# A layer with eight routed experts: rows routed in four batches inside the drain, into a region of the slot buffer for each expert

## The chip, the core and the metric

The kernel runs on one core of one Trainium2 chip. The metric is the device time of one execution in microseconds (us), from launch to the last write. Of three runs before the change the median was 661.65 us, the lowest 660.37, the highest 662.13.

## What is computed

2048 rows of 128 numbers (32 samples of 64 tokens) pass through three blocks. Each adds its result to the rows. The third block sends each row to one of eight experts:

```python
x = x + xattn(layernorm(x), ctx_1024, ...)       # 16 heads of 64, 128 context rows a sample
x = x + attn(layernorm(x), ...)                  # causal linear attention, then a gelu MLP
x = x + ffn(layernorm(x), ...)                   # ffn, cut to what matters:
    gate_logits = x @ gate_w.T + gate_b + expert_bias
    top_idx = argmax(gate_logits, axis=-1)
    for e in range(8):
        h = relu(x @ w1[e] + b1[e]);  y = h @ w2[e] + b2[e]
        out = out + (top_idx == e) * y
```

## The kernel before

**The pipeline.** The 2048 rows are 16 groups of 128. A group passes five stages, one in each of five successive steps: `xf` and `xb` (cross attention, front and back), `lf` and `lb` (linear attention), `f` (the MLP, and at its end the gate). In step s the engines hold group s in `xf`, s-1 in `xb`, s-2 in `lf`, s-3 in `lb`, s-4 in `f`. There are 20 steps, 0 to 19; in the last four, **the drain**, no new group enters and ever fewer stages are filled. Each engine has its own program, `step`, whose list of `on(stage, work)` lines is the order of its work in every step; an engine goes strictly down that list and waits on semaphores. Nothing is reordered at run time.

**The gate.** At the end of a step DVE (VectorE) writes the eight gate logits of group s-4: `f_finish`, `r_normalise` (which makes `z_r` and the group's part of `records`: the normalised row, the row itself and its number, 257 words), then `r_turned`, and `r_logits` (L972) as its last work in the step. POOL (GpSimd) makes the reciprocal roots in between (`rstd_of_r`, L1190). For the linear attention `l_split` on POOL (L1210, L1212) splits `h_t`, and `l_values` on PE (TensorE, L419) waits for it.

**Routing.** After step 19 DVE routes all 16 groups at once (L1052 to L1098): the expert of each row; then two matmuls (L597, L598) count, for each expert, the rows ahead of each row in its group and in each group; a running sum over the 16 groups; the number of 128-row tiles that each expert needs, and where the tiles of an expert begin; from that the slot of each row (L1086, semaphore `slots_known`), and last a word for each four tiles that holds the experts' numbers (L1098, `experts_known`).

**Scatter.** POOL then writes each group's records to their slots in `slots_dram`, one indirect DMA for each group (L1250, 16 of them). The buffer has 24 tiles of 128 slots (`NS`); a single DMA (L322) has filled it with an empty record, after the last context load. A record with an empty row number is dropped when results are written.

**Experts.** SP (SyncE) waits for all 16 scatters, then loads tile after tile from `slots_dram`, normalised part and rest apart (L335, L336; in the loop L341, L343), four tiles ahead of PE. For each tile PE transposes it (`e_z`, L603), multiplies it up (`e_up`, L611) and down (`e_down`, L618); ACT (ScalarE) copies the expert's first weights (L776), and POOL writes the 128 results to their rows (L1258). There are always 24 tiles. PE's order begins with `e_z` of tiles 0 and 1, then `e_up` of tile 0. The experts' numbers are read from `experts_of` into registers by PE, ACT and DVE (L287), once for each four tiles.

Of the kernel before, what the change touches and what calls it, by code (L numbers as in the profile page):

```python
# [9 lines left out]
NE = 8  # L10
P = 128
# [7 lines left out]
NS = -(-(NT + NE - 1) // RING) * RING  # L19
# [37 lines left out]
def perceiver_layer(nc, x, ctx, wts, out, slots):  # L57
# [25 lines left out]
    R = Banks(7, 1, ["rank"], F.after(NG))  # L83
    E = Banks(0, 8, [(n, r) for r in range(RING) for n in ("z", "hA", "hB", "y")],
              {**XF.after(NG), **XB.after(NG), **LF.after(NG), **LB.after(NG), **R.after(1)})

    es = ExitStack()
    with es:  # L88
# [70 lines left out]
        thresholds = sb("thresholds", [P, NT])  # L159
        tile_no = sb("tile_no", [P, NS])  # L160
        earlier_expert = sb("earlier_expert", [P, NE, NE])
        earlier_row = sb("earlier_row", [P, P])
        ones = sb("ones", [P, P])
        iota_e = sb("iota_e", [P, NE])
        tile_ends = sb("tile_ends", [1, NS, NE])
# [4 lines left out]
        per_tile = sb("per_tile", [1, 1 + NS + 1])  # L170
        packed = sb("packed", [1, 2, NS // RING])
        experts_of = sb("experts_of", [1, NS // RING], I32)
# [11 lines left out]
        slot_rest = attn_weights[:, 0:NS * (REC - D)].rearrange("p (n c) -> p n c", c=REC - D)  # L184
# [69 lines left out]
        experts_known, slots_known = sem("experts_known"), sem("slots_known")  # L254
# [12 lines left out]
        def steps(engine, step):  # L267


            def pairs(s):  # L270
                return [s - lag if 0 <= s - lag < NG else None for lag in range(LAG + 1)] \
                    + [s + 1 if s + 1 < NG else None]
            for s in range(LAG):
                step(*pairs(s))
            with engine.Fori(LAG, NG - 1) as s:
                step(s, s - 1, s - 2, s - 3, s - 4, s + 1)
            for s in range(NG - 1, NG + LAG):
                step(*pairs(s))
# [11 lines left out]
        def tile_steps(engine, tiles):  # L290
            tiles(0, True, False)
            with engine.Fori(1, NS // RING - 1) as i:
                tiles(i, False, False)
            tiles(NS // RING - 1, False, True)

        @block.sync
        def _(sp):
# [33 lines left out]
            sp.wait_ge(slots_written, 16 * NT)  # L331
            for stage in (XB, LB):
                sp.wait_ge(bank_filled[stage.bank("out")], stage.count("out", NG - 1) + 1)
            for r in range(RING):
                sp.dma_start(slot_z[:, r, :], slots_v[r, :, 0:D]).then_inc(z_loaded[r], 16)  # L335
                sp.dma_start(slot_rest[:, r, :], slots_v[r, :, D:REC]).then_inc(rest_loaded[r], 16)  # L336
            with sp.Fori(1, NS // RING) as i:
                for r in range(RING):
                    bank = E.bank(("z", r))
                    sp.wait_ge(bank_filled[bank], E.count(("z", r), i - 1) + 1)  # L340
                    sp.dma_start(slot_z[:, r, :], slots_v[RING * i + r, :, 0:D]).then_inc(z_loaded[r], 16)  # L341
                    sp.wait_ge(rest_loaded[r], 16 * i)
                    sp.dma_start(slot_rest[:, RING * i + r, :], slots_v[RING * i + r, :, D:REC])\  # L343
                      .then_inc(rest_loaded[r], 16)
            for r in range(RING):
                sp.wait_ge(tokens_written[r], 16 * (NS // RING))

        @block.tensor
        def _(pe):
# [198 lines left out]
            def step(xf, xb, lf, lb, f, gi):  # L548
# [31 lines left out]
                on(f, f_down)  # L580
                on(lf, l_scores)
# [12 lines left out]
            pe.wait_ge(chosen_ready, 1)  # L594
            bank, filled = chunk(R, "rank", 0)
            flat = chosen[:].rearrange("p t e -> p (t e)")
            mm(bank[:, 0:NT * NE], earlier_row[:], flat, start=True, stop=True)  # L597
            mm(bank[:, NT * NE:2 * NT * NE], ones[:], flat, start=True, stop=True).then_inc(filled, 1)  # L598
# [47 lines left out]
        def _(act):  # L646
# [92 lines left out]
            def step(xf, xb, lf, lb, f, gi):  # L739
# [54 lines left out]
        def _(dve):  # L794
# [179 lines left out]
            def step(xf, xb, lf, lb, f, gi):  # L974
# [17 lines left out]
                on(lf, l_phi, 3)  # L992
                on(xf, x_clip, 0, 0)
# [15 lines left out]
                on(f, r_logits)  # L1009

# [28 lines left out]
            of_route = Own(route_step, 1 << 30)  # L1039

            def now(instruction):
                of_route.land(0, instruction)

            def by_tile(tile):
                return tile[:].rearrange("p (t e) -> p t e", e=NE)

            def over_tiles(row):
                return row.unsqueeze(1).to_broadcast([P, NT, NE])

            w = [by_tile(t) for t in work]  # L1050
            taken(F, "gate", NG - 1)
            now(V.tensor_tensor(logits[:], logits[:], over_tiles(expert_bias_row[:]), ALU.add))  # L1052
            now(V.tensor_reduce(best[:, 0, :], logits[:], AX.X, ALU.max))
            now(V.tensor_tensor(w[0], logits[:], best[:, 0, :].unsqueeze(2).to_broadcast([P, NT, NE]), ALU.is_ge))
            now(V.scalar_tensor_tensor(out=w[1], in0=w[0], scalar=-float(NE), in1=over_tiles(iota_e[:]),
                                       op0=ALU.mult, op1=ALU.add))
            now(V.tensor_reduce(best[:, 1, :], w[1], AX.X, ALU.min))
# [241 lines left out]
```

## Time and profile before

| | us |
|---|---|
| median of 3 runs (lowest, highest) | 661.65 (660.37, 662.13) |
| the profiled execution, its own time | 659.63 |
| its span, first to last instruction | 657.9 |
| PE busy in it | 545.5 |
| DVE busy | 398.0 |
| ACT busy | 349.5 |
| POOL busy | 124.9 |

The profile is of one execution. The page gives busy times, the span in 40 slices, the DMA queues, the chain of work that ended last, and the costliest groups of instructions. The trace behind it can be asked for instructions in order of time, for what an engine waited for, and for busy times of any stretch. PE's busy share covers the whole span, so the places where the kernel waits are to be sought in the slices and in the timeline. In the timeline a row has a start, a duration, the engine, the line of the kernel, the operation, output and inputs, and in brackets how long the engine was idle before it and who released it. An "SPq" row is the issue of a DMA by SP.

### The profile page before, as it was taken

What the parts mean: (1) busy time and instruction counts of PE and PEld (TensorE: products, weight loads), DVE (VectorE), ACT (ScalarE), POOL (GpSimd) and SP (SyncE); (2) the same over time, 40 slices, a digit from 0 to 9 for tenths busy, and PEclk for the clock granted to TensorE, in tenths of its full rate; (3) what the DMA queues carried; (4) which work ended last, traced back from release to release, by engine and by line L of the source; (5) the groups of instructions that cost most, each with busy time, mean ns of one, the idle gap of its engine ahead of it and who ended that gap; (6) DMA issues with size and microseconds to landing.
All of it is one profiled execution on the core that took longest, in us unless ns stands there. A gap on an engine that the chain in (4) does not pass through costs nothing. (4 is left out here: it accounts for less than half of the span.)

```text
span 657.9 us, 18024 instructions
## 1 busy us (share of the span) xinstructions
PE 545.5 (83%) x6270; PEld 474.9 (72%) x6271; DVE 398.0 (60%) x1300; ACT 349.5 (53%) x642; POOL 124.9 (19%) x210
## 2 busy tenths in 40 slices
PE   0878899998999999999999999999999764106995
PEld 0856768797877878797979787787878654105995
DVE  0455666668686767667676768676765542603664
ACT  0235546575666666575757566666656424002552
POOL 4010111202112020212020211202020100172444
PEclk9979999999999999999999999999999877556999
DMA  8600000000000000000000000097000000023330
GB/s 241 171 0 10 9 10 2 9 2 8 0 8 0 8 1 7 8 0 8 0 8 0 8 0 8 0 209 246 2 2 1 2 1 0 0 104 99 93 83 10
DMA packets 25920, 22.69 MB, mean 34 GB/s; under 512 B 4038, under 2 KB 22001, under 8 KB 25888
## 3 DMA queue, kind: packets, MB, share of 16 engines
q1 hardware_dynamic: 22352, 18.43, 10.2%
q0 software_dynamic: 1808, 3.82, 1.9%
q8 instruction: 20, 0.33, 0.2%
q10 hardware_dynamic: 1728, 0.01, 0.2%
q14 instruction: 12, 0.10, 0.0%
HBM read 15.94 MB, written 6.84 MB: 35 GB/s over the span
## 5 line engine op out<-in xcount | busy, mean ns | idle before, releaser
L716 ACT ACTIVATE probs<-clipped 128x512 f32<-128x512 f32 x64 | 40.3, 630 | 86.5 <-DVE clipped L894 86.4
L433 PE MATMUL bank<-lat_t,attn_weights 128*128 128x128 f32 x512 | 73.6, 289 | 0.6 <-DVE t_lo L878 0.5
L485 PE MATMUL bank<-h_t,attn_weights 128*128 128x128 f32 x512 | 69.8, 281 | 1.0 <-DVE h_t L872 0.6
L433 PEld LDWEIGHTS bank<-lat_t,attn_weights 128*128 128x128 f32 x512 | 63.6, 196 | 4.2 <-DVE t_lo L878 0.7
L485 PEld LDWEIGHTS bank<-h_t,attn_weights 128*128 128x128 f32 x512 | 63.8, 196 | 1.8 <-issue 0.8
L885 DVE SCALAR_TENSOR_TENSOR qk_t<-bank,phi_exp 128x512 f32<-128x512 f32 x64 | 44.2, 691 | 27.6 <-ACT phi_exp L726 27.3
L878 DVE TENSOR_TENSOR t_lo<-bank,t_hi 128x512 fp32r<-128x512 f32 x64 | 44.0, 687 | 20.8 <-ACT t_hi L691 20.8
L894 DVE TENSOR_SCALAR clipped<-bank 128x512 f32<-128x512 f32 x64 | 43.9, 686 | 20.7 <-PE bank L421 20.5
L722 ACT ACTIVATE neg_relu<-bank 128x512 f32<-128x512 f32 x64 | 38.3, 598 | 27.0 <-PE bank L485 27.0
L457 PE MATMUL bank<-v_x,probs 128*64 128x65 f32 x1024 | 43.9, 227 | 9.1 <-ACT v_x L680 8.0
L691 ACT ACTIVATE t_hi<-bank 128x512 fp32r<-128x512 f32 x64 | 38.2, 596 | 24.5 <-PE bank L433 24.5
L1190 POOL TENSOR_TENSOR rstd_in<-var_in,minus_half 128x3 f32<-128x3 f32 x16 | 13.8, 864 | 182.8 <-DVE var_in L834 176.6
L457 PEld LDWEIGHTS bank<-v_x,probs 128*64 128x64 f32 x1024 | 35.3, 137 | 18.2 <-DVE lat_t L872 6.9
L726 ACT ACTIVATE phi_exp<-neg_relu 128x512 f32<-128x512 f32 x64 | 40.3, 630 | 2.1
L680 ACT ACTIVATE v_x<-bank 128x512 f32<-128x512 f32 x64 | 37.5, 586 | 0.0
L899 DVE TENSOR_TENSOR a_t<-bank,causal 128x512 f32<-128x512 f32 x32 | 21.9, 686 | 21.6 <-PE bank L504 21.6
L776 ACT ACTIVATE o_x<-e_w 128x512 f32 x24 | 15.0, 630 | 37.0 <-PE bank L603 20.2
L603 PE MATMUL bank<-ident,o_l 128*128 128x128 f32 x24 | 7.3, 305 | 32.1 <-DMA o_l<-slots_dram 30.7
L709 ACT ACTIVATE ot_l<-bank 128x512 f32<-128x512 f32 x32 | 18.9, 598 | 28.0 <-PE bank L466 27.9
L419 PE MATMUL bank<-t_hi,ctx_lo 128*128 128x512 f32 x64 | 30.9, 483 | 3.2 <-DVE clipped L894 3.1
L1205 POOL TENSOR_TENSOR ctx_lo<-ctx_t,ctx_hi 128x256 fp32r<-128x256 f32 x16 | 11.7, 728 | 112.3 <-ACT ctx_hi L685 112.3
L473 PE MATMUL bank<-attn_weights,ot_x 128*128 128x128 f32 x256 | 32.8, 281 | 0.0
(187 smaller groups left out, 1286.9 us busy)
## 6 DMA issues: line engine op xcount, KB each, us to landing
slots_dram<-empty_record SPq DMA_DIRECT2D x1, 3084.0 KB, 15.9
ctx_in<-in_ctx_dram SPq DMA_DIRECT2D x16, 128.0 KB, 2.2
e_w<-in_L_ffn_w_dram SPq DMA_DIRECT2D x1, 2048.0 KB, 21.4
attn_weights<-slots_dram SPq DMA_DIRECT2D x24, 64.5 KB, 2.0
o_l<-slots_dram SPq DMA_DIRECT2D x24, 64.0 KB, 1.9
state<-in_x_dram SPq DMA_DIRECT2D x1, 960.0 KB, 9.3
e_w<-in_L_xattn_Wq_dram SPq DMA_DIRECT2D x1, 512.0 KB
e_w<-in_L_xattn_Wkv_dram SPq DMA_DIRECT2D x1, 512.0 KB
```

What stands on the lines that cost most here:

```text
L433: last = mm(bank[:, m * P:(m + 1) * P], absorbed[:, 4 * k + m, :], lat_t[:], start=True, stop=True)
L457: last = mm(bank[b * NL:(b + 1) * NL, m * (DH + 1):(m + 1) * (DH + 1)], probs[:, b, h * NL:(h + 1) * NL], v_x[:, b, h, :], start=True, sto ...
L473: last = mm(bank[:, 0:D], ot[:, c * P:(c + 1) * P], wo[:, c, :], start=(c == 0), stop=(c == 7))
L485: last = mm(bank[:, m * P:(m + 1) * P], w[:, c * P:(c + 1) * P], h_t[:], start=True, stop=True)
L680: nc.scalar.activation(dst, src(bank), ACT.Copy).then_inc(drained, 1)
L691: nc.scalar.activation(t_hi[:, 4 * k:4 * k + 4, :], bank[:].rearrange("p (m t) -> p m t", m=4), ACT.Copy).then_inc(t_hi_ready, 1)
L716: nc.scalar.activation(probs[:, b, c * 512:(c + 1) * 512], clipped[:, n % 2, :], ACT.Exp, scale=SCALE).then_inc(probs_ready, 1)
L722: nc.scalar.activation(neg_relu[:, k % 2, :], bank[:], ACT.Relu, scale=-1.0).then_inc(relu_ready, 1)
L726: nc.scalar.activation(phi_exp[:, k % 2, :], neg_relu[:, k % 2, :], ACT.Exp, scale=-1.0).then_inc(phi_exp_ready, 1)
L878: V.tensor_tensor(t_lo[:, 4 * k:4 * k + 4, :], bank[:].rearrange("p (m t) -> p m t", m=4), t_hi[:, 4 * k:4 * k + 4, :].bitcast(F32), ALU.s ...
L885: V.scalar_tensor_tensor(out=qk_t[:, 4 * k:4 * k + 4, :].rearrange("p a b -> p (a b)"), in0=bank[:], scalar=0.0, in1=phi_exp[:, k % 2, :], ...
L894: V.tensor_scalar(clipped[:, n % 2, :], bank[:], -CLIP / SCALE, CLIP / SCALE, ALU.max, ALU.min).then_inc(drained, 1)
```

## The change

The slot buffer gets a region of 2048 slots for each expert (`NS` is now 8 x 16 tiles, so 16384 rows); the number of tiles that are worked on stays 24 and is now called `MT`. A row's slot is then the expert's region plus the number of rows of that expert ahead of it, which does not depend on later groups. So the 16 groups are routed in four batches: groups 0 to 11 in step 16, 12 and 13 in step 18, 14 in step 19, and 15 after it. The choice of experts (`route_choose`) stands in the middle of DVE's step, the two counting matmuls (`rank`) behind `f_down` on PE, the slots (`route_slots`) at the end of DVE's step. A running count `base` goes from batch to batch, and begins at the regions' starts. POOL's scatters stand at the end of its steps: groups 0 to 2 in step 16, 3 to 7 in step 17, 8 to 13 in step 18, 14 in step 19, 15 behind it. The buffer is emptied in 16 DMAs, one behind each context load. Since the tiles of an expert no longer stand behind those of the one before, DVE works out the first row of each of the 24 tiles (`row_of`, semaphore `rows_known`), and SP reads it into a register ahead of each tile's loads.

```diff
-NS = -(-(NT + NE - 1) // RING) * RING
+MT = -(-(NT + NE - 1) // RING) * RING
+NS = NE * NT
+BATCHES = ((0, 12), (12, 14), (14, 15), (15, 16))
+BATCH_OF_STEP = {NG: 0, NG + 2: 1, NG + 3: 2}
+SCATTERED_IN_STEP = {NG: (0, 3), NG + 1: (3, 8), NG + 2: (8, 14), NG + 3: (14, 15)}
...
+            def empty_slots(g):
+                sp.dma_start(slots_v[bass.ds(g * (NS // NG), NS // NG)].rearrange("n p c -> p n c"),
+                             empty_record[:].unsqueeze(1).to_broadcast([P, NS // NG, REC])).then_inc(slots_emptied, 16)
+            sp.wait_ge(empty_ready, 3)
+            empty_slots(0)
             with sp.Fori(1, NG) as g:
                 sp.wait_ge(z_in_ready, g)
                 sp.dma_start(ctx_in[:], ctx_v[g]).then_inc(ctx_loaded, 16)
-            sp.wait_ge(empty_ready, 3)
-            sp.dma_start(slots_v.rearrange("n p c -> p n c"),
-                         empty_record[:].unsqueeze(1).to_broadcast([P, NS, REC])).then_inc(slots_emptied, 16)
+                empty_slots(g)
...
-            sp.wait_ge(slots_written, 16 * NT)
+            def load_slots(i, r):
+                row = sp.value_load(row_of[0:1, bass.ds(RING * i + r, 1)], min_val=0, max_val=(NS - 1) * P)
+                sp.dma_start(slot_z[:, r, :], slots[bass.ds(row, P), 0:D]).then_inc(z_loaded[r], 16)
+                if not isinstance(i, int):
+                    sp.wait_ge(rest_loaded[r], 16 * i)
+                sp.dma_start(slot_rest[:, RING * i + r, :], slots[bass.ds(row, P), D:REC]).then_inc(rest_loaded[r], 16)
             for stage in (XB, LB):
                 sp.wait_ge(bank_filled[stage.bank("out")], stage.count("out", NG - 1) + 1)
+            sp.wait_ge(rows_known, 1)
+            sp.wait_ge(slots_written, 16 * NT)
...
+            def rank(n):                                  # PE
+                first, end = BATCHES[n]
+                width = (end - first) * NE
+                pe.wait_ge(chosen_ready, n + 1)
+                bank, filled = chunk(R, ("rank", n), 0)
+                flat = chosen[:, first:end, :].rearrange("p t e -> p (t e)")
+                mm(bank[:, 0:width], earlier_row[:], flat, start=True, stop=True)
+                mm(bank[:, width:2 * width], ones[:], flat, start=True, stop=True).then_inc(filled, 1)
...
                 on(f, f_down)
+                on(batch, rank)
                 on(lf, l_scores)
...
+            def route_slots(n):                           # DVE
...
+                V.tensor_tensor(w[0][:, 0, :], totals[:, 0, :], before, ALU.add)
+                if tiles > 1:
+                    now(V.tensor_copy(w[0][:, 1:, :], totals[:, 1:, :]))
+                a, b, reach = w[0], w[1], 1
+                while reach < tiles:
+                    V.tensor_copy(b[:, 0:reach, :], a[:, 0:reach, :])
+                    now(V.tensor_tensor(b[:, reach:, :], a[:, reach:, :], a[:, 0:tiles - reach, :], ALU.add))
+                    a, b, reach = b, (w[2] if b is w[1] else w[1]), 2 * reach
...
+                now(V.tensor_tensor(w[3], b, chosen[:, first:end, :], ALU.mult))
+                now(V.tensor_reduce(best[:, 0, first:end], w[3], AX.X, ALU.add))
+                V.tensor_copy(slot_of[:, first:end], best[:, 0, first:end]).then_inc(slots_known, 1)
...
                 on(lf, l_phi, 3)
+                on(batch, route_choose)
                 on(xf, x_clip, 0, 0)
...
                 on(f, r_logits)
+                on(batch, route_slots)
...
+            route_choose(len(BATCHES) - 1)
+            route_slots(len(BATCHES) - 1)
...
+            V.tensor_scalar(row_of[:], rows_skipped[:], float((NS - 1) * P), None, ALU.min).then_inc(rows_known, 1)
...
                 on(xb, rstd_of_x1)                        # POOL
+                on(scattered, scatter)
+            def scatter(pairs):
+                pool.wait_ge(slots_emptied, 16 * NG)
+                for t in range(*pairs):
+                    batch = [n for n, (first, end) in enumerate(BATCHES) if first <= t < end][0]
+                    pool.wait_ge(slots_known, batch + 1)
+                    pool.wait_ge(z_r_ready, t + 1)
+                    pool.sem_inc(pool_waits_passed, 1)
+                    pool.indirect_dma_start(slots, bass.IndirectOffsetOnAxis(ap=slot_of[:, t:t + 1], axis=0),
+                                            records[:, t, :], None).then_inc(slots_written, 16)
```

The order on DVE where step 16 ends and step 17 begins, before the change (`logits` is the last work of step 16, `h_t` the first of step 17):

```order
L840 TENSOR_SCALAR h_z<-state,mv_x,rstd_x 128x128
L968 COPY zr_t<-bank 128x128
L972 TENSOR_TENSOR logits<-bank,gate_b_row 128x8
L872 TENSOR_SCALAR h_t<-bank,cols 128x128
L908 TENSOR_SCALAR den_l<-bank 128x4
```

And with the change, the last part of it:

```order
L1040 TENSOR_TENSOR work<-work 128x64
L1039 COPY work<-work 128x64
L1040 TENSOR_TENSOR work<-work 128x32
L1046 COPY base<-work 128x8
L1047 TENSOR_TENSOR work<-bank,base 128x8
L1048 TENSOR_TENSOR work<-bank,work 128x88
L1050 TENSOR_TENSOR work<-work,chosen 128x96
L1051 TENSOR_REDUCE best<-work 128x12
L1052 CAST slot_of<-best 128x12
L896 TENSOR_SCALAR h_t<-bank,cols 128x128
```

Between `logits` (now L996) and `h_t` (now L896) there are now 16 instructions of `route_slots(0)`, of which these are the last nine.

POOL from the end of step 16 to the start of step 18, before:

```order
L1190 TENSOR_TENSOR rstd_x<-var_x,minus_half 128x2
L1210 CAST h_hi<-h_t 128x128
L1212 TENSOR_TENSOR h_lo<-h_t,h_hi 128x128
L1190 TENSOR_TENSOR rstd_z<-var_z,minus_half 128x1
L1190 TENSOR_TENSOR rstd_r<-var_r,minus_half 128x1
L1218 TENSOR_TENSOR zf_b<-zf,b_row 128x128
```

With the change:

```order
L1240 TENSOR_TENSOR rstd_x<-var_x,minus_half 128x2
L1300 DMA slots_dram<-records,slot_of 16384x257 x3
L1260 CAST h_hi<-h_t 128x128
L1262 TENSOR_TENSOR h_lo<-h_t,h_hi 128x128
L1240 TENSOR_TENSOR rstd_z<-var_z,minus_half 128x1
L1240 TENSOR_TENSOR rstd_r<-var_r,minus_half 128x1
L1268 TENSOR_TENSOR zf_b<-zf,b_row 128x128
L1300 DMA slots_dram<-records,slot_of 16384x257 x5
```

Three scatters now stand ahead of `l_split` of step 17, and five ahead of `rstd_of_z` of step 18; six and two more stand in steps 18 and 19, where the order before had all sixteen behind step 19.

SP at the first two tiles (`o_l` is where the normalised part goes, `attn_weights` where the rest goes), with the change:

```order
L345 TENSOR_LOAD row_of
L345 ISA x2
L346 ISA
L346 DMA o_l<-slots_dram 128x128
L349 ISA
L349 DMA attn_weights<-slots_dram 128x129
```

Before, the two DMA rows (L335, L336) followed each other tile after tile with nothing between them; now each tile's pair has a table read and its register work ahead of it.

## Rows read from the trace of the kernel before

**Rows 1.** The page's TensorE clock in 40 slices of 16.4 us, tenths of full speed.

```profile
PEclk9979999999999999999999999999999877556999
```

**Rows 2.** Timeline of DVE and PE from the last gate logits to the slots.

```profile
564.44 0.17 DVE L972 TENSOR_TENSOR logits<-bank,gate_b_row 128x8 f32<-128x8 f32 x1 [0.69 <-PE bank L546]
...
566.60 0.79 PE L597 MATMUL bank<-chosen,earlier_row 128*128 128x128 f32 x2 [2.20 <-DVE chosen L1058]
...
567.86 0.29 DVE L1063 COPY work<-bank 128x128 f32<-128x128 f32 x1 [1.31 <-PE bank L598]
568.18 0.17 DVE L1066 COPY work<-work 128x8 f32<-128x8 f32 x1
568.27 0.27 DVE L1067 TENSOR_TENSOR work<-work 128x120 f32<-128x120 f32 x1
...
572.87 0.17 DVE L1086 CAST slot_of<-best 128x16 uint32<-128x16 f32 x1
```

**Rows 3.** Timeline of the scatter, the first tile loads and the first transposes.

```profile
573.95 1.12 POOL L1250 DMA_INDIRECT slots_dram<-records,slot_of  x1 [11.76 <-DVE slot_of L1086]
...
593.13 0.96 POOL L1250 DMA_INDIRECT slots_dram<-records,slot_of  x1 [0.31 <-issue]
595.82 0.35 SPq L335 DMA_DIRECT2D o_l<-slots_dram  x1
...
596.69 0.42 SPq L335 DMA_DIRECT2D o_l<-slots_dram  x1
...
598.97 0.47 PE L603 MATMUL bank<-ident,o_l 128*128 128x128 f32 x1 [0.78 <-DMA o_l<-slots_dram]
```

**Rows 4.** Timeline of steps 16 and 17, where the first batch now stands.

```profile
504.04 0.29 DVE L927 TENSOR_TENSOR zf<-bank,records 128x128 f32<-128x128 f32 x1 [3.29 <-PE bank L473]
...
507.75 0.69 DVE L899 TENSOR_TENSOR a_t<-bank,causal 128x512 f32<-128x512 f32 x1 [2.47 <-PE bank L504]
...
513.74 0.17 DVE L972 TENSOR_TENSOR logits<-bank,gate_b_row 128x8 f32<-128x8 f32 x1 [0.48 <-PE bank L546]
...
514.74 0.41 DVE L872 TENSOR_SCALAR h_t<-bank,cols 128x128 f32<-128x128 f32 x1 [0.83 <-PE bank L413]
...
523.76 0.48 PE L419 MATMUL bank<-wv_hi,h_lo 128*128 128x512 f32 x1
```

**Rows 5.** Timeline of steps 18 and 19: POOL's roots, the gate of step 18, DVE in step 19.

```profile
546.61 0.55 POOL L1190 TENSOR_TENSOR rstd_z<-var_z,minus_half 128x1 f32<-128x1 f32 x1 [12.96 <-DVE var_z L834]
...
552.02 0.17 DVE L972 TENSOR_TENSOR logits<-bank,gate_b_row 128x8 f32<-128x8 f32 x1 [0.69 <-PE bank L546]
...
552.76 0.41 DVE L872 TENSOR_SCALAR f_t<-bank,cols 128x128 f32<-128x128 f32 x1 [0.57 <-PE bank L413]
...
559.98 0.29 DVE L955 TENSOR_TENSOR f_sum<-bank,zf_b 128x128 f32<-128x128 f32 x1 [6.81 <-PE bank L538]
...
561.64 0.55 POOL L1190 TENSOR_TENSOR rstd_r<-var_r,minus_half 128x1 f32<-128x1 f32 x1 [11.56 <-DVE var_r L834]
```

**Rows 6.** Two stretches: length; busy time (instructions) of each engine; clock; DMA share, GB/s.

```profile
398.50:429.10 30.60, 28.97 (x359) 25.24 (x359) 21.50 (x70) 19.63 (x35) 4.98 (x9) 1.00 0.02 4
429.10:459.80 30.70, 29.07 (x367) 25.35 (x370) 21.61 (x70) 19.63 (x35) 4.97 (x9) 1.00 0.90 244
```

**Rows 7.** Reads of `experts_of` by PE: duration in ns min/median/max, first and last start.

```profile
L287 PEldq TENSOR_LOAD <-experts_of x6: 296/314/497, 575.1 to 641.2; - x6
...
L287 PEldq FUSED_REGOPS  x6: 151/154/168, 575.7 to 641.6; - x6
```

**Rows 8.** Groups of POOL by line: busy us, mean ns; idle time before, by releaser.

```profile
L1258 POOL DMA_INDIRECT out_dram<-o_l,token_no x24 | 23.6, 983 | 36.2 <-DVE o_l L1124 32.9 <-issue 3.4
```

**Rows 9.** DMA issues of the page: size, us from issue to landing.

```profile
slots_dram<-empty_record SPq DMA_DIRECT2D x1, 3084.0 KB, 15.9
```

**Rows 10.** Timeline of the start: first two context loads issued, the second load read.

```profile
23.20 27.31 SPq L319 DMA_DIRECT2D ctx_in<-in_ctx_dram  x2
...
45.65 0.47 DVE L851 BATCH_NORM_STATS2 st_in<-ctx_in 128x6 f32<-128x128 f32 x2
```

More of the change, by code:

```diff
@@ L253, in perceiver_layer @@
         chosen_ready = sem("chosen_ready")
-        experts_known, slots_known = sem("experts_known"), sem("slots_known")
+        experts_known, slots_known, rows_known = sem("experts_known"), sem("slots_known"), sem("rows_known")
         slots_written = sem("slots_written")
@@ L591, in _ @@
             steps(pe, step)
[L594 to L598, printed above, removed]
+            rank(len(BATCHES) - 1)
             def e_z(i, r):
@@ L737, in f_gelu, with step @@
                 act.wait_ge(table_in, g + 1)
-            def step(xf, xb, lf, lb, f, gi):
+            def step(xf, xb, lf, lb, f, gi, batch, scattered):
                 on(xf, x_context)
@@ L972, in r_logits, with now, by_tile @@
                 V.tensor_tensor(logits[:, g, :], bank[:, 0:NE], gate_b_row[:], ALU.add).then_inc(drained, 1)
-            def step(xf, xb, lf, lb, f, gi):
+            of_route = Own(route_step, 1 << 30)
+            def now(instruction):
+                of_route.land(0, instruction)
+            by_expert = work[3][:].rearrange("p (e t) -> p e t", e=NE)
+            def by_tile(n, tile):
+                first, end = BATCHES[n]
+                return tile[:, 0:(end - first) * NE].rearrange("p (t e) -> p t e", e=NE)
@@ new lines, in route_choose @@
+            def route_choose(n):
+                first, end = BATCHES[n]
+                shape = [P, end - first, NE]
+                taken(F, "gate", end - 1)
+                lg, w = logits[:, first:end, :], [by_tile(n, t) for t in work]
+                largest, number = best[:, 0, first:end], best[:, 1, first:end]
+                now(V.tensor_tensor(lg, lg, expert_bias_row[:].unsqueeze(1).to_broadcast(shape), ALU.add))
+                now(V.tensor_reduce(largest, lg, AX.X, ALU.max))
+                now(V.tensor_tensor(w[0], lg, largest.unsqueeze(2).to_broadcast(shape), ALU.is_ge))
+                now(V.tensor_tensor(w[1], w[0], expert_m8[:].unsqueeze(1).to_broadcast(shape), ALU.mult))
+                now(V.tensor_reduce(number, w[1], AX.X, ALU.min))
+                V.tensor_tensor(chosen[:, first:end, :], expert_m8[:].unsqueeze(1).to_broadcast(shape),
+                                number.unsqueeze(2).to_broadcast(shape), ALU.is_equal).then_inc(chosen_ready, 1)
@@ L975, in step @@
+            def step(xf, xb, lf, lb, f, gi, batch, scattered):
                 on(xf, affine_out, XF, "lat", lat_t, 0)
@@ L1036, in _ @@
             steps(dve, step)
[L1039 to L1057, printed above, removed]
-            V.tensor_tensor(chosen[:], over_tiles(expert_m8[:]), best[:, 1, :].unsqueeze(2).to_broadcast([P, NT, NE]),
-                            ALU.is_equal).then_inc(chosen_ready, 1)
@@ L1094, in _ @@
+            now(V.tensor_scalar(per_tile[0:1, 1:1 + MT], per_tile[0:1, 1:1 + MT], float(NE - 1), None, ALU.min))
+            column = [per_tile[0:1, m:m + MT - RING + 1:RING] for m in range(RING + 2)]
             now(V.tensor_copy(packed[:, 0, :], column[RING + 1]))
```

126 lines of the change are left out of this document (62 added, 64 removed).

## The prediction

> **What bounds the kernel now.** I read the slices first. The clock granted to TensorE is full up to the drain, then 0.8, 0.7, 0.7, 0.5 in the slices from 510 us on, and back at 0.9 only in the expert stage [rows 1]. So the end of the drain is the place to open: PE's clock does not fall where it works without a pause. The timeline shows a row of hand-overs. The last logits start at 564.44 and DVE has the slots at 573.04 [rows 2]; POOL's first scatter starts at 573.95, the sixteenth at 593.13, that is 1.28 us for each, and SP's first load follows at 595.82 [rows 3]. PE takes up work that lasts with the second transpose at 598.97, 2.28 us after that tile's load was issued at 596.69 [rows 3]. From the last logits to there, PE does two matmuls of routing in 34.5 us. The chain runs through DVE, POOL's sixteen scatters, the landing, the load. The rest of the span I take as it is.
>
> **Prices.** A DVE step of routing on eight columns lasts 0.17, and the next that waits for it starts 0.03 later (567.86 + 0.29 to 568.18): 0.20. One that is not waited for costs 0.09 (568.18 to 568.27), and one of 120 columns 0.27 [rows 2], with its gap 0.30, so I take 0.28 for 88 or 96.
>
> **What goes.** The scatters and the one big routing, 34.5 us from the last logits to the second transpose.
>
> **What comes in their place, after the last logits.** The logits, 0.20. `route_slots(2)` for group 14 still stands ahead: three waited-for steps and three others, 0.9. `route_choose(3)`: six steps, 1.2. `rank(3)`: four passes on eight columns. Four passes on 128 columns at half clock took 1.26 (566.60 to 567.86) [rows 2]; half of that is the other end, and I take 1.05, near the upper, because the clock stays low. `route_slots(3)`: 0.95. So the slots are known 4.3 after the last logits start. The hand-over to POOL took 0.91 (573.04 to 573.95), and a scatter from start to SP's go-ahead 2.69 (593.13 to 595.82) [rows 2, 3]: 7.9. Tile 14's scatter runs beside `route_choose(3)` and is over by then. `rows_known` needs ten more DVE steps on 8 to 192 columns, some 2.9, against 3.6 for the scatter, so it stays hidden by 0.7. `experts_known` comes about 1.65 later, still ahead of the second transpose.
>
> SP now reads `row_of` ahead of each tile. No row shows SP doing that; PE's reads of a like table show it: 0.50 for the first, 0.31 in the middle, and 0.15 of register work; from the start of the first read to the start of its register work 0.6 passed [rows 7]. I take 0.9 for the first read with its address work (bounds 0.5 and 1.5), and 0.5 for the second. The second load then comes at 7.9 + 0.9 + 0.87 + 0.5 = 10.2, and its transpose 2.28 later: 12.4. **The end shrinks by 34.5 - 12.4 = 22.1 us.** In the expert loop SP's read costs 0.5 a tile, in the time by which loads run ahead, four tiles; I put nothing for it.
>
> **What the drain pays.** This part decides the size.
> - `route_choose(0)` in step 16: six steps of 0.28, 1.7. DVE sits idle for 3.29 ahead of L927 in that step [rows 4]; hidden.
> - `rank(0)` on PE behind `f_down`: four passes at full clock, half of 1.26, so up to 0.6, and at least nothing. DVE waits for the next PE result with 2.47 of idle time (L899 on L504) [rows 4], so PE is late there and the delay is passed on: 0.5.
> - `route_slots(0)` at the end of step 16: eight waited-for steps at 0.28 and eight others at 0.09, 2.9. It stands ahead of `h_t`, which started 1.00 after the logits [rows 4]. Now it starts 0.2 + 2.9 = 3.1 after: **2.1 late**. Everything of group 15 in step 17 hangs on `h_t`, so this is on the path.
> - `rank(1)` and `rank(2)` stand where PE waits for DVE's `z_r`. `route_choose(1)` and `(2)` are six steps of 0.2 each; the second lies in the 6.81 that DVE is idle in step 19 [rows 5], the first in the like gap of step 18. Hidden.
> - `route_slots(1)`: five steps at 0.2 and five at 0.09, 1.45, ahead of `f_t`, which started 0.74 after the logits; now 1.65 after: **0.9 late** [rows 5].
> - POOL's scatters. Three stand ahead of `l_split` of step 17: known at 517.3 with the delays so far, plus 0.91, three times 1.28 and about 0.75 for the split, done at 522.8; L419 needs it at 523.76 + 2.6 = 526.4 [rows 4]: 3.5 to spare. Five stand ahead of `rstd_of_z`, in a gap of 12.96 of which 0.91 + 6.4 are used: 5.7 to spare. Six stand ahead of the last `rstd_of_r`, the last two waiting for batch 1: over at about 561.2, needed at 561.64 + 3.5 = 565.1 [rows 5]: 3.9 to spare. Cost nothing; if a scatter took 1 us longer, 2.1 of step 18 would show.
>
> Sum of the drain: 0.5 + 2.1 + 0.9 = 3.5.
>
> **The buffer's emptying.** 128 tiles instead of 24, so 16.8 MB instead of 3.2, in 16 parts of 8 tiles. A part is a third of what landed in 15.9 us [rows 9], so an estimate of 5.3 us in a step of 30.6. The step that carried both the old emptying and the expert weights, 244 GB/s at a DMA share of 0.90, holds the same 70 instructions of DVE, 35 of ACT, 9 of POOL, with the same busy times to 0.1 us, as the quiet step before it [rows 6]. So it costs nothing there. At the start, part 0 goes ahead of the second context load, issued at 23.20 and read at 45.65 [rows 10]: 22 us, enough for both.
>
> **The sum.** 22.1 - 3.5 = 18.6 us less. The profiled execution took 659.63 for a span of 657.9; so 641.0 for it. It lies 2.0 below the median of the three runs, 661.65, and a new median should stand like the old one: **643.0**.
>
> **The rivals.**
> - *The drain pays nothing.* If the work of step 17 hangs on something else that is late, the 3.5 go: 639.5. Against it: PE's first wait of step 17 is for `h_t` itself. 0.10.
> - *The clock.* The pause at the end of step 16 gets 2.1 us longer, and after such pauses the clock drops [rows 1]. If PE then runs at 1.2 GHz through all of steps 17 and 18, the 38 us from 514.74 to 552.76, now at 0.7 to 0.8, with about half of it PE's own work, would grow by some 8 us: 651. 0.10.
> - *The scatters don't leave the end.* If POOL reaches the six of step 18 so late that they end up behind step 19, 6 x 1.28 = 7.7 come back: 650.7. Their wait is for `slots_known` of batch 1 only for two of the six. 0.07.
> - *POOL and DVE get in each other's way (slower).* Fourteen scatters now run beside DVE's work. If x is what each takes beyond 1.28, the drain pays 3x - 3.5, 5x - 5.7 and 6x - 3.9; that eats the 18.6 at x = 2.3. At three times the price, x = 2.56, it pays 22.7: 665.7. Against it: the first scatter, beside DVE's last routing steps, took 1.12 against 0.96 for the last [rows 3], and the 24 writes of results beside a busy DVE 0.98 [rows 8]. 0.03.
>
>   The Trainium skill (SBUF — State Buffer, section "SBUF: two separate sides") speaks for this rival: DVE in its fast mode locks GpSimd out of a port they share, and GpSimd then cannot write the descriptors of its DMAs; it tells of a DMA of about 620 ns that took about 3100 beside a copy. By those figures x would be 2.5 and the change a loss of some 3 us; the rows above do not agree.
> - *The emptying slows every step.* 16 times 0.5 us would give 651; it would take 1.2 a step to lose all. Against it [rows 6]. 0.03.
>
> **How the numbers follow.** The forecast gets 0.65. Its own range: first table read from -0.4 to +0.6, `rank(0)` -0.5, hand-over to POOL -0.6, the phase of the clock in drain and expert stage 2 us either way: 640 to 647. The range reaches to the first three rivals: 638.5 to 650.5. Faster by over 0.3% (about what a measurement of this kernel tells from no change) holds for all but the two last and what I have not thought of: 0.95; slower 0.04, same 0.01.
>
> **What would show it.** Right: one scatter left after the last logits, the second transpose some 12.4 after them; `h_t` of step 17 some 3.1 after the logits of step 16; `f_t` of step 19 1.65 after its logits; a context load every 30.6 us. Wrong: scatters longer than 2 us, POOL's last `rstd_of_r` starting late behind a scatter, steps longer than 30.6, a PE clock of 0.5 throughout steps 17 and 18, or SP's table reads above 1 us so that transposes wait for loads in the expert loop.

## The result and the profile after

The changed kernel takes 641.43 us (median of 4 runs, 640.98 to 642.69) where the kernel before took 661.01 beside it (660.27 to 662.13): a ratio of 0.9705, with a 95% interval of 0.9684 to 0.9727. The forecast was 643.0. The profiled execution took 641.28 for a span of 639.5; that of before 659.63 for 657.9, so the two traces lie 18.35 apart, against 18.6 in the sum. Executions of one kernel differ too: over all of those timed here, the kernel before took from 658.89 to 662.87.

The page's clock line after the change (beside [rows 1]):

```profile
PEclk9979999999999999999999999999999978756999
```

The drain's dip is there again: 0.7 to 0.8, then 0.5, before the expert stage is back at 0.9. The timeline of the end, to be read beside [rows 2, 3]: start, duration, engine, line, operation, in brackets the idle time before and its releaser.

```profile
568.55 0.17 DVE L996 TENSOR_TENSOR logits<-bank,gate_b_row 128x8 f32<-128x8 f32 x1 [0.69 <-PE bank L563]
...
572.45 0.15 DVE L1052 CAST slot_of<-best 128x1 uint32<-128x1 f32 x1
...
573.41 0.97 POOL L1300 DMA_INDIRECT slots_dram<-records,slot_of  x1 [2.03 <-issue]
...
575.04 0.17 DVE L1139 TENSOR_SCALAR row_of<-rows_skipped 1x24 int32<-1x24 f32 x1
...
577.09 0.35 SPq L346 DMA_DIRECT2D o_l<-slots_dram  x1
...
578.77 0.33 SPq L346 DMA_DIRECT2D o_l<-slots_dram  x1
...
580.62 0.47 PE L627 MATMUL bank<-ident,o_l 128*128 128x128 f32 x1 [1.18 <-DMA o_l<-slots_dram]
```

One scatter is left where sixteen stood. From the last logits to the second transpose 12.07 us pass; before, 34.53 (564.44 to 598.97). From that transpose to the end of the span it is 58.9 in both traces. `row_of` is ready at 575.21, and SP still waits 0.8 for the scatter after it, so the new table hides behind the scatter.

Against that the last logits come 4.11 later (568.55 against 564.44). Where this arises, step by step, needs two more rows of before, the logits of step 15 and PE's transposes of the first heads of cross attention in step 16:

```profile
490.07 0.17 DVE L972 TENSOR_TENSOR logits<-bank,gate_b_row 128x8 f32<-128x8 f32 x1 [0.42 <-PE bank L546]
...
501.62 0.60 PE L466 MATMUL bank<-ident,o_x 128*128 128x128 f32 x4
```

The changed kernel from there on, beside [rows 4, 5]:

```profile
490.18 0.17 DVE L996 TENSOR_TENSOR logits<-bank,gate_b_row 128x8 f32<-128x8 f32 x1 [0.41 <-PE bank L563]
...
502.44 0.65 PE L483 MATMUL bank<-ident,o_x 128*128 128x128 f32 x4 [0.55 <-DVE o_x L936]
...
507.23 0.36 PE L572 MATMUL bank<-chosen,earlier_row 128*128 128x96 f32 x2
...
507.75 1.16 PE L521 MATMUL bank<-qk_t 64*64 64x64 f32 x64
...
514.99 0.17 DVE L996 TENSOR_TENSOR logits<-bank,gate_b_row 128x8 f32<-128x8 f32 x1 [0.48 <-PE bank L563]
...
518.01 0.40 DVE L896 TENSOR_SCALAR h_t<-bank,cols 128x128 f32<-128x128 f32 x1
...
523.11 0.45 POOL L1262 TENSOR_TENSOR h_lo<-h_t,h_hi 128x128 fp32r<-128x128 f32 x1
...
526.88 0.48 PE L436 MATMUL bank<-wv_hi,h_lo 128*128 128x512 f32 x1
...
555.29 0.17 DVE L996 TENSOR_TENSOR logits<-bank,gate_b_row 128x8 f32<-128x8 f32 x1 [0.69 <-PE bank L563]
...
556.86 0.41 DVE L896 TENSOR_SCALAR f_t<-bank,cols 128x128 f32<-128x128 f32 x1
...
565.74 0.57 POOL L1240 TENSOR_TENSOR rstd_r<-var_r,minus_half 128x1 f32<-128x1 f32 x1 [4.81 <-DVE var_r L858]
```

The logits of step 15 stand 0.11 later than before, those of step 16 1.25, `h_t` 3.27, the logits of step 18 still 3.27, `f_t` of step 19 4.10 and the last logits 4.11: three jumps and nothing between. POOL has `h_lo` done 3.3 ahead of the matmul that needs it, and it still has 4.81 idle ahead of the last root: its scatters are out of the way. The first of the two stretches of [rows 6]:

```profile
399.50:430.10 30.60, 28.98 (x360) 25.23 (x358) 21.53 (x69) 19.64 (x36) 4.97 (x9) 1.00 0.13 39
```

A step carries a part of the emptying (DMA share 0.13 where it was 0.02) and is as long as before: from one step's logits to those ten steps on, ending with step 14, it takes 306.04 us (154.11 to 460.15), and 305.99 before (154.04 to 460.03). The scatters by line: duration in ns min/median/max, first and last start.

```profile
L1300 POOL DMA_INDIRECT slots_dram<-records,slot_of x16: 960/965/1116, 519.0 to 573.4; - x16
```

Fourteen of them run ahead of the last logits, beside DVE's work, and take what they took behind it: the sixteen of before have 959/963/1117.

### The profile page after: what moved, and what is told of

Its sections match the earlier page's. It is cut to its first block, busy times and chain, and to the rows that moved or that the text cites. A ratio compares the mean times of both kernels' runs of the same rounds, so it can differ in the third digit from the quotient of the medians.

```text
span 639.5 us, 18284 instructions
## 1 busy us (share of the span) xinstructions
PE 548.0 (86%) x6282; PEld 477.1 (75%) x6283; DVE 402.9 (63%) x1345; ACT 349.9 (55%) x642; POOL 125.5 (20%) x211
## 4 chain that ended last, share of the span: by engine, by line
PE 62%; DVE 17%; issue 10%; ACT 4%; DMA 2%; POOL 2%; SPq 1%; DVEq 1%; ACTq 0%; POOLq 0%
PE bank L450 10%; PE bank L502 9%; PE bank L474 6%; PE bank L490 5%; PE bank L483 4%; PE bank L635 4%; PE bank L642 3%; DVE clipped L918 3%; PE bank L436 3%; PE bank L521 3%; PE bank L438 3%; PE bank L437 3%; PE bank L548 2%; PE bank L555 2%; DVE z_in L864 2%
## 5 line engine op out<-in xcount | busy, mean ns | idle before, releaser
L436 PE MATMUL bank<-t_hi,ctx_lo 128*128 128x512 f32 x64 | 30.9, 483 | 3.3 <-DVE clipped L918 3.1
L436 PE MATMUL bank<-wv_hi,ctx_lo 128*128 128x512 f32 x64 | 29.5, 460 | 3.4 <-ACT v_x L704 2.9
```

Source lines behind the costliest of these rows:

```text
L436: mm(bank[:], left_lo, right_hi, start=True, stop=False)
```

## The experiments

The kernel before ran beside each of them; "after" is the changed kernel. Distances are compared inside a trace, since the start of PE's first work moves by up to 2.2 us between executions (15.39 to 17.55).

**1. The region for each expert alone: one batch behind the drain, all scatters at the end.**

```diff
-BATCHES = ((0, 12), (12, 14), (14, 15), (15, 16))
+BATCHES = ((0, 16),)
-BATCH_OF_STEP = {NG: 0, NG + 2: 1, NG + 3: 2}
-SCATTERED_IN_STEP = {NG: (0, 3), NG + 1: (3, 8), NG + 2: (8, 14), NG + 3: (14, 15)}
+BATCH_OF_STEP = {}
+SCATTERED_IN_STEP = {}
...
-            scatter((NT - 1, NT))
+            scatter((0, NT))
```

> The regions, the emptying in 16 parts and SP's table reads stay; all 16 groups are routed in one batch after the last logits, and all 16 scatters follow it. My theory (the gain is the scatters leaving the end; regions and emptying cost nothing in the loop): from the last logits to the second transpose some 34.0 us (routing 6.7, hand-over 0.8, sixteen scatters 19.2, landing 2.6, SP's reads and loads 4.5) against 34.5 before, the logits of step 16 to 19 at their old distances; so 660.5 us against 661.0 before, within 0.3%. Rival (the emptying slows the steps, 13.7 MB more): 16 steps that are longer than 30.6 us, 0.3 us each give 665.5.

Measured: 660.93 (659.26 to 661.41), ratio 0.9992 (0.9974 to 1.001). The timeline of its end:

```profile
566.37 0.17 DVE L996 TENSOR_TENSOR logits<-bank,gate_b_row 128x8 f32<-128x8 f32 x1 [0.69 <-PE bank L563]
...
574.02 1.11 POOL L1300 DMA_INDIRECT slots_dram<-records,slot_of  x1 [9.91 <-DVE slot_of L1052]
...
593.16 0.96 POOL L1300 DMA_INDIRECT slots_dram<-records,slot_of  x1 [0.30 <-issue]
...
600.34 0.48 PE L627 MATMUL bank<-ident,o_l 128*128 128x128 f32 x1 [1.18 <-DMA o_l<-slots_dram]
```

33.97 from the last logits to the second transpose, against 34.53 in the kernel before; the drain, from the logits of step 15 to the last, has 74.32 against 74.37. The regions, the sixteen parts of the emptying and the table reads neither gain nor cost anything that the times tell (the interval holds 1); the gain comes with the batches.

**2. The batches as in after, but all scatters behind step 19.**

```diff
-SCATTERED_IN_STEP = {NG: (0, 3), NG + 1: (3, 8), NG + 2: (8, 14), NG + 3: (14, 15)}
+SCATTERED_IN_STEP = {}
...
-            scatter((NT - 1, NT))
+            scatter((0, NT))
```

> Four batches of routing as in the changed kernel, but all 16 scatters stand on POOL behind step 19. Theory (scatters on POOL are what bounded the end): POOL is free after its last root at 566.3 and begins with group 0 then, since 14 groups are known; the sixteenth scatter starts 15 times 1.28 later, at 585.6 instead of 573.4: 12.2 us more than the changed kernel, 653.6 us. Rival (the gain is the routing that left the end, the scatters would overlap anyway): near 641.4, at most 645.

Measured: 654.47 (653.92 to 656.43), ratio 0.9893 (0.9859 to 0.9927).

```profile
570.30 1.11 POOL L1300 DMA_INDIRECT slots_dram<-records,slot_of  x1 [0.41 <-issue]
...
572.18 0.17 DVE L996 TENSOR_TENSOR logits<-bank,gate_b_row 128x8 f32<-128x8 f32 x1 [0.69 <-PE bank L563]
...
589.46 0.96 POOL L1300 DMA_INDIRECT slots_dram<-records,slot_of  x1 [0.30 <-issue]
...
596.51 0.48 PE L627 MATMUL bank<-ident,o_l 128*128 128x128 f32 x1 [1.17 <-DMA o_l<-slots_dram]
```

The second transpose comes 24.33 after the logits: 12.3 more than in after, and the median is 13.0 above. The fifteen scatters ahead of the last one take 19.16 (570.30 to 589.46). They cost less than that, since POOL begins 1.88 ahead of the last logits, and since after, too, needs 4.86 from its last logits to its last scatter: 12.42 is left. Set between experiment 1 and after, this divides the gain at the end: with the routing in batches it shrinks from 33.97 to 24.33, with the scatters moved too to 12.07. Its times aren't to be read as finely, since the drain of the profiled execution is a long one (80.90; see 6).

**3. Twice the emptying: each part also goes to a spare buffer.**

```diff
-                sp.dma_start(slots_v[bass.ds(g * (NS // NG), NS // NG)].rearrange("n p c -> p n c"),
+                for region in (slots_v, spare_v):
+                    sp.dma_start(region[bass.ds(g * (NS // NG), NS // NG)].rearrange("n p c -> p n c"),
...
-                pool.wait_ge(slots_emptied, 16 * NG)
+                pool.wait_ge(slots_emptied, 16 * (2 * NG))
```

> The changed kernel, with each part of the emptying issued a second time into a spare buffer of the same size that nothing reads: 33.7 MB instead of 16.8. Theory (transfers in the loop have room): the steps stay at 30.6 us, 641.4 us within 0.3%; the first context load behind two parts at the start lands some 6 us later than with one and is still in time. Rival (each part costs its step something): twice the cost of the change; 0.3 us a step would give 646.

Measured: 641.57 (640.51 to 644.21), ratio 0.9714 (0.9672 to 0.9755); no different from after. Ten steps, taken as above, last 306.03 us (154.40 to 460.43). The slowest context load landed after 9.2 us instead of 8.0, out of the 30.6 of a step.

**4. All twelve scatters of batch 0 at the end of step 16 on POOL.**

```diff
-SCATTERED_IN_STEP = {NG: (0, 3), NG + 1: (3, 8), NG + 2: (8, 14), NG + 3: (14, 15)}
+SCATTERED_IN_STEP = {NG: (0, 12), NG + 2: (12, 14), NG + 3: (14, 15)}
```

> The changed kernel, with the scatters of groups 0 to 11 all at the end of step 16 on POOL, ahead of the split of step 17, instead of 3 there, 5 in step 17 and 4 in step 18. Theory (a scatter is covered only up to the next work of POOL that somebody waits for): in the changed kernel the split was done 3.3 us before PE took it (h_lo at 523.56, L436 at 526.88); nine more scatters of 1.28 are 11.5, so PE waits 8.2 us there: 649.6 us. Rival (POOL's place in the drain is free): 641.4.

Measured: 650.89 (650.71 to 651.02), ratio 0.9841 (0.9808 to 0.9875).

```profile
534.07 0.96 POOL L1300 DMA_INDIRECT slots_dram<-records,slot_of  x1 [0.30 <-issue]
535.42 0.45 POOL L1262 TENSOR_TENSOR h_lo<-h_t,h_hi 128x128 fp32r<-128x128 f32 x1
536.01 0.77 PE L436 MATMUL bank<-wv_hi,h_lo 128*128 128x512 f32 x1 [7.84 <-POOL h_lo L1262]
```

PE waits 7.84 for POOL's split, and the kernel is 9.5 slower than after. In the traces step 17, from logits to logits, is 9.15 longer: `l_values` (L436) starts 8.15 later behind `h_t`, and from it to the logits of the step 12.53 pass at a clock of 0.77 where after has 11.53 at 1.00, so that the wait costs another 1.00 behind it. POOL's slack is real and not large: it is the split of the scatters over four steps that keeps them hidden.

**5. The choice of batch 0 moved behind the division of the fourth heads.**

```diff
-                on(batch, route_choose)
                 on(xf, x_clip, 0, 0)
                 on(xb, divide_heads, XB, 3, o_x, of_x)
+                on(batch, route_choose)
```

> The changed kernel with one line moved: the choice of experts stands on DVE behind the division of the cross attention's fourth group of heads (L936) instead of ahead of it. Theory (in step 16 PE's transpose of the first heads waits for that division, so the choice was not hidden): the transpose that started at 502.44 starts at 501.7, and the logits of step 16 come 0.7 us earlier, at 514.3; the time 640.7, too little for the times to tell, so the timeline decides. Rival (the step was late for another reason): both stand where they were.

Measured: 640.38 in one run.

```profile
490.22 0.17 DVE L996 TENSOR_TENSOR logits<-bank,gate_b_row 128x8 f32<-128x8 f32 x1 [0.42 <-PE bank L563]
...
501.76 0.60 PE L483 MATMUL bank<-ident,o_x 128*128 128x128 f32 x4
...
514.30 0.17 DVE L996 TENSOR_TENSOR logits<-bank,gate_b_row 128x8 f32<-128x8 f32 x1 [0.48 <-PE bank L563]
...
568.78 0.17 DVE L996 TENSOR_TENSOR logits<-bank,gate_b_row 128x8 f32<-128x8 f32 x1 [0.69 <-PE bank L563]
```

PE's transpose no longer waits and the logits of step 16 come 0.69 earlier; the last logits, though, come 0.23 later than in after's trace. The difference arises between the logits of steps 16 and 18, 41.21 us against 40.30. I first read this as given back: a pause on PE at another place, and so a longer stretch at half clock. The next two runs were made to test that reading.

**6. Both kernels once more.** The kernels of 5 and of after, run and traced again.

> The changed kernel itself once more, for a second trace of it: does PE's granted clock in step 17 differ from execution to execution of one kernel? In its first trace the 10.2 us from h_t of step 17 on had a clock of 0.82, and 23.42 lay between the logits of steps 16 and 17; in the traces of the two kernels whose gain in step 16 was given back they were 0.74 with 24.00 and 0.74 with 22.90. Theory (the clock follows the place of the pauses, so one kernel repeats it): 0.80 to 0.84 and 23.3 to 23.5 again, 641.4 us. Rival (it is chance): 0.74 comes up here too, and the distance is some 0.6 longer.

> The choice of batch 0 behind the division of the fourth heads, which had one look only, timed in rounds. Theory (the 0.7 won in step 16 is given back in steps 17 and 18 because PE runs at half clock for longer after the pause): 641.2, not to be told from the changed kernel, clock 0.74 in the 10.2 us from h_t on. Rival (that trace was a chance one): 640.7, 0.7 below the changed kernel, clock 0.82.

Measured: after 642.48 (639.80 to 644.67), ratio 0.9711 (0.9678 to 0.9745); with the choice moved 640.00 (638.85 to 641.42), ratio 0.9695 (0.9669 to 0.972). The stretch of 10.2 us from `h_t` of step 17 on, then step 18 from logits to logits, of the first and the second trace of after (columns as in [rows 6]):

```profile
518.00:528.20 10.20, 9.15 (x85) 8.28 (x86) 6.09 (x19) 6.34 (x11) 3.82 (x5) 0.82 0.12 40
...
538.41:555.29 16.88, 10.55 (x112) 9.04 (x112) 7.71 (x34) 5.11 (x9) 6.83 (x9) 0.71 0.12 43
```

```profile
519.10:529.30 10.20, 9.52 (x83) 8.66 (x83) 6.20 (x19) 5.90 (x11) 3.82 (x5) 0.73 0.11 40
...
540.10:558.99 18.89, 12.28 (x112) 10.94 (x112) 7.69 (x33) 5.10 (x9) 6.47 (x9) 0.59 0.10 36
```

My reading falls. One and the same kernel shows a clock of 0.82 and 0.71 in one execution and 0.73 and 0.59 in another; the same 112 matmuls keep PE busy for 10.55 and for 12.28 us, and step 18 is 2.0 longer. The second trace with the choice moved had 0.80, and its last logits came 53.63 after those of step 16, where after had 53.56 and 56.13 in its two traces. So nothing shows that the gain is given back. What repeats is step 16 itself, from the logits of step 15 to its own: 24.81 and 24.80 us in the two traces of after, 24.08 and 24.08 with the choice moved. The rows of the second trace with the choice moved:

```profile
489.81 0.17 DVE L996 TENSOR_TENSOR logits<-bank,gate_b_row 128x8 f32<-128x8 f32 x1 [0.42 <-PE bank L563]
...
513.89 0.17 DVE L996 TENSOR_TENSOR logits<-bank,gate_b_row 128x8 f32<-128x8 f32 x1 [0.48 <-PE bank L563]
```

The five runs with the choice moved have a median of 640.36, the eight of after 641.58. The move gains the 0.7 that both traces show in step 16; the times don't contradict it, but with spreads of 2.6 and 4.9 they don't measure it.

**7. `route_slots(0)` moved into step 17, ahead of `l_finish`; its eight scatters at that step's end.**

```diff
-SCATTERED_IN_STEP = {NG: (0, 3), NG + 1: (3, 8), NG + 2: (8, 14), NG + 3: (14, 15)}
+SCATTERED_IN_STEP = {NG + 1: (0, 8), NG + 2: (8, 14), NG + 3: (14, 15)}
...
+                if s == NG + 1:
+                    route_slots(0)
                 on(lb, l_finish)
...
-                on(batch, route_slots)
+                if s in (NG + 2, NG + 3):
+                    route_slots(batch)
```

> The changed kernel, with the slots of batch 0 on DVE in the middle of step 17, ahead of l_finish, where DVE was idle for 2.56 us, instead of at the end of step 16; the scatters of groups 0 to 7 then stand at the end of step 17, 8 to 13 in step 18. Theory (h_t waits behind route_slots(0), 2.0 us on the path): h_t of step 17 starts 1.0 after the logits instead of 3.0; l_finish may start 0.5 late; 639.9 us. Rival (step 17 hangs on something else): 641.4, with h_t earlier and the rest of the step where it was.

Measured: 640.96 (639.96 to 642.83), ratio 0.9704 (0.9676 to 0.9733).

```profile
516.00 0.17 DVE L996 TENSOR_TENSOR logits<-bank,gate_b_row 128x8 f32<-128x8 f32 x1 [0.48 <-PE bank L563]
...
517.63 0.41 DVE L896 TENSOR_SCALAR h_t<-bank,cols 128x128 f32<-128x128 f32 x1 [1.45 <-PE bank L430]
```

`h_t` stands 1.63 behind the logits of step 16 instead of 3.02, but the time is not to be told from after. It is not the 1.00 of before: `h_t` waits for PE's transposes (L430), as it did there, and the 32 matmuls ahead of them (L537) take 1.07 us where they took 0.70. The trace has a clock of 0.74 in the 10.2 us behind `h_t`, and its last logits come 77.87 behind those of step 15, 0.50 less than in the first trace of after. By the runs in 6 a single trace can't say where the rest of the 1.4 went.

**8. All three moved: the choice behind the fourth heads, the counting ahead of `f_down`, the slots into gaps of DVE in steps 17 and 19.** `route_slots(0)` is cut in two, sums and places, since the gap ahead of `l_finish` doesn't hold it all. The scatters stand as in experiment 7.

```diff
-                on(f, f_down)
                 on(batch, rank)
+                on(f, f_down)
...
                 on(f, affine_out, F, "h", f_t, 6)
+                if s == NG + 3:
+                    route_slots(1)
...
+                if s == NG + 1:
+                    route_sums(0)
                 on(gi, in_stats)
                 on(lb, l_finish)
+                if s == NG + 1:
+                    route_places(0)
+                if s == NG + 3:
+                    route_slots(2)
...
                 on(f, r_logits)
-                on(batch, route_slots)
```

> All of the routing of the drain moved into idle time: the choice behind the heads' division, the counting matmuls ahead of f_down where PE waits for the gelu, the sums of batch 0 ahead of l_finish and its slots behind it in step 17, the slots of batches 1 and 2 in step 19 behind f_t and ahead of f_finish; scatters as in the run before it. Theory (the drain's 4.1 us are exactly these pieces): the logits of steps 16 to 19 come at the distances that they had before the change, the last at 564.5; from there the second transpose 11.2 later instead of 12.1, since the slots of group 14 are done; 5.0 us less than the changed kernel, 636.4. Rival (the drain's length is set by PE's clock, which the pauses lower): 640 or more, with PE's clock at 0.5 for as long as in the changed kernel.

Measured: 637.22 (635.53 to 639.06), ratio 0.9651 (0.9628 to 0.9674); the interval ends below that of after (0.9684 to 0.9727).

```profile
489.72 0.17 DVE L996 TENSOR_TENSOR logits<-bank,gate_b_row 128x8 f32<-128x8 f32 x1 [0.43 <-PE bank L563]
...
513.38 0.17 DVE L996 TENSOR_TENSOR logits<-bank,gate_b_row 128x8 f32<-128x8 f32 x1 [0.48 <-PE bank L563]
514.43 0.41 DVE L896 TENSOR_SCALAR h_t<-bank,cols 128x128 f32<-128x128 f32 x1 [0.89 <-PE bank L430]
...
552.36 0.41 DVE L896 TENSOR_SCALAR f_t<-bank,cols 128x128 f32<-128x128 f32 x1 [0.57 <-PE bank L430]
...
564.06 0.17 DVE L996 TENSOR_TENSOR logits<-bank,gate_b_row 128x8 f32<-128x8 f32 x1 [0.69 <-PE bank L563]
...
575.36 0.47 PE L627 MATMUL bank<-ident,o_l 128*128 128x128 f32 x1 [1.18 <-DMA o_l<-slots_dram]
575.62 1.91 PE L635 MATMUL bank<-ot_l,o_x 128*128 128x128 f32 x8
```

The logits of step 15, the last that the change leaves alone, stand at 489.72 here, at 490.18 in after and at 490.07 before. From there to the last logits pass 74.34 us here, 78.37 in after and 74.37 before; the profiled execution is the fastest of its five, but the trace of experiment 9, with the same routing, has 74.42. So the whole price that the drain paid can be avoided: it was the place of DVE's and PE's routing work. Another 0.77 is won at the end, 11.30 from the last logits to the second transpose instead of 12.07, since the slots of group 14 are now done ahead of the last logits.

**9. The same, and SP reads the first two rows of the table before it waits for the scatter.**

```diff
             sp.wait_ge(rows_known, 1)
+            first_rows = [row_at(r) for r in range(2)]
             sp.wait_ge(slots_written, 16 * NT)
+            for r in range(2):
+                load_z(r, first_rows[r])
...
```

> The run before it, and SP reads the first two rows of the table while the last scatter is landing, then issues both normalised parts ahead of both rests. Theory (the table reads at the head of the expert stage are on the path): first load 0.1 instead of 1.0 after the scatters, the second transpose 1.5 earlier: 634.9 us. Rival (the first weights or the experts' numbers are then what is late): the transposes come earlier and the first product (L635 in the changed kernel) does not; 636.4.

Measured: 636.15 (635.47 to 636.72), ratio 0.9629 (0.9609 to 0.9649), the lowest median of all.

```profile
564.93 0.17 DVE L1010 TENSOR_TENSOR logits<-bank,gate_b_row 128x8 f32<-128x8 f32 x1 [0.69 <-PE bank L577]
...
574.43 1.08 PE L641 MATMUL bank<-ident,o_l 128*128 128x128 f32 x2 [7.06 <-DMA o_l<-slots_dram]
575.38 2.04 PE L649 MATMUL bank<-ot_l,o_x 128*128 128x128 f32 x8
```

The two transposes start from 574.43 on, 9.5 behind the last logits at 564.93, and the first product 10.45 behind them (11.56 in experiment 8). The second transpose, expected 1.5 earlier, is 1.2 earlier by the load of its weights (575.03, that is 10.10 behind the last logits, against 11.29). The intervals of the two experiments overlap, so the times don't show this last step; the timeline does.

## Why the prediction was right

| term | forecast | measured |
|---|---|---|
| `route_choose(0)` | 0 | 0.72 |
| `rank(0)` | 0.5 | 0.42 |
| `route_slots(0)`, ahead of `h_t` | 2.1 | 2.02 |
| `route_slots(1)`, ahead of `f_t` | 0.9 | 0.83 |
| drain, sum | 3.5 | 4.11 (0.11 is there ahead of the change's work) |
| last logits to slots known | 4.3 | 4.05 |
| hand-over to the scatter | 0.91 | 0.81 |
| scatter to the first load | 3.59 | 3.68 |
| first to second load | 1.37 | 1.68 |
| second load to its transpose | 2.28 | 1.85 |
| end, shrinks by | 22.1 | 22.46 |
| net | 18.6 | 18.35 |

**The end.** Its five terms held to 0.43 each, with errors of both signs. SP's first table read had no row in the trace before; the price taken from PE's reads gave a first load that was off by 0.09. The expected 0.7 by which the table hides behind the scatter measured 0.8.

**The drain.** The late starts of `h_t` and `f_t` are shown by the timelines, and experiments 8 and 9 show that they and the two smaller terms were the whole price.

**What is luck.** The drain cost 0.61 more than forecast and the end gave 0.36 more, so the net misses by 0.25 only. And a second trace of the same kernel has a drain that is 2.57 longer (experiment 6): had that execution been the profiled one, the net would have looked some 2.6 smaller. The range allowed 2 us either way for the clock; no row of before gave this figure, and the two traces show that it was about right.

**The mis-sized term** is the one put at nothing. For `route_choose(0)` I read the 3.29 us that DVE is idle ahead of `l_finish`, and took the gap as cover. But the division of the fourth heads stands between the choice and that gap, and PE's transposes wait for it: the heads of cross attention and their transposes take turns in one bank of PSUM, the memory that PE writes to (bank 2 in the kernel), so a transpose of the first heads can't start until the fourth have been read out. Before, PE came to that transpose without a wait (501.62); now 0.55 <- `o_x` stands in its bracket. With the choice behind the division, the wait is gone in both traces (experiments 5 and 6).

**The scatters.** The forecast slack of 3.5 ahead of `l_split` measured 3.3. The rival of POOL and DVE in each other's way did not come: sixteen scatters, fourteen of them in the drain's steps, took 965 ns in the middle and 1116 at most, against 963 and 1117 before. The price told of in the Trainium skill (SBUF — State Buffer, "SBUF: two separate sides"), about 3100 ns for a DMA that takes about 620 alone, shows nowhere in this drain; whether DVE was in its fast mode beside any of the scatters no row says. Experiments 2 and 4 move the same scatters and lose what their place costs.

**The other rivals.** *The drain pays nothing* falls by the 4.11. *The scatters don't leave the end* falls by the one scatter that is left; experiment 2 builds that case. *The emptying* falls by experiments 1 and 3. *The clock* did not come in the first trace (0.82 in the stretch after `h_t`, 0.83 in the like one of before), but the second trace of after shows a third of it: 56.13 instead of 53.56 us of drain. It differs between executions of one kernel, so it is no fixed cost of the change. The trace of experiment 2 has it too (18.85 us for step 18, at 0.59); those of before and of experiments 1, 8 and 9 have 16.75 to 16.87 at 0.71 to 0.73. Whether the change makes such an execution more frequent isn't shown.

**From the trace to the median.** The expert stage was to pay nothing for SP's reads, and paid nothing (58.9 us in both traces). For the profiled execution the forecast was 641.0, and it took 641.28. The 1.6 by which the median lies under the forecast are of the last step: I put it 2.0 above the profiled execution, as before, and it lies 0.15 above.

## What to carry to other kernels

When work is put into an engine's idle time, look at what stands between it and that idle time, and who waits for each of those instructions; the gap itself hides only what comes behind the last of them. If a result's address needs no more than its own class's count, it can be written as soon as it is known, and the writes can be spread over steps as far as the slack of the engine that issues them goes. Where a low clock comes and goes within a stage, trace the same kernel twice before explaining a difference of 2 us.

## What the runs showed of the hardware

The granted clock of the drain is no property of a kernel: step 18 ran at 0.71 and at 0.59 in two executions of one program, 16.88 and 18.89 us long. After's runs spread from 639.80 to 644.67, those of experiment 9 from 635.47 to 636.72. The Trainium skill (TensorE: Matmul & The Clock Gate, section "Part 1: The HAM clock gate") says of the slow matmuls at a kernel's start that they vary from run to run, and puts their cost below one per cent of a typical span. The two traces show a like spread at another place, in the drain: 2.57 us in some 640, 0.4%.

The issue of the emptying's parts by SP: duration in ns min/median/max, first and last start, and landing in us.

```profile
L328 SPq DMA_DIRECT2D slots_dram<-empty_record x16: 390/391/4711, 18.1 to 429.8; - x16
...
DMA to landing us min/median/max: 5.7/6.0/12.7
```

One issue took 4.71 us and one part 12.7 to land, against 0.39 and 6.0 in the middle, while the stretch from 17 to 19 us moved 347 GB/s: at the start, when the weights had just been issued, one issue held SP for that long; in the traces of experiments 1, 3 and 8 the like issue took 4.72 to 4.74. It cost nothing here: SP's next issue, of the second context load, starts at 23.17, and at 23.20 before, and that load is first read at 45.66, and at 45.65 before [rows 10].
